# Attention by pairs of heads, each head on half of the array in plain fp32, in a kernel of two MoE layers around attention

**Trace summary.** How to read it: one execution, slowest core, us unless ns; L and a number is a source line. 1 busy time by engine, 2 the same in 40 slices (tenths; PEclk the granted TensorE clock), 3 DMA queues, 4 the chain that set the end, 5 groups by cost and what they waited for, 6 DMA issues and landing times.

```text
span 456.7 us, 6534 instructions; the slowest of 8 cores (452.3 to 456.7 us)
## 1 busy us (share of the span) xinstructions
PE 423.1 (93%) x2078; PEld 305.1 (67%) x2078; DVE 323.8 (71%) x705; ACT 291.4 (64%) x659; POOL 275.1 (60%) x227
## 2 busy tenths in 40 slices
PE   6896988999889999999999999999998799987997
PEld 3463656777557777777777777777776557765774
DVE  1493788758877767787688877777568974697555
ACT  3442552646547797799878888887888544443543
POOL 1228683568664466778756778877821857552652
PEclk9999897999999999999999999999999999998999
DMA  6911990000000000000000000202150030000000
GB/s 144 315 50 19 370 367 16 2 0 1 0 1 1 2 0 1 0 2 0 2 0 1 1 1 0 71 1 96 79 207 1 1 133 6 0 1 1 24 2 23
DMA packets 4866, 22.21 MB, mean 49 GB/s; under 512 B 1056, under 2 KB 1824, under 8 KB 4064
## 3 DMA queue, kind: packets, MB, share of 16 engines
q1 hardware_dynamic: 4256, 15.11, 10.2%
q0 software_dynamic: 576, 6.68, 4.1%
HBM read 14.58 MB, written 7.21 MB: 48 GB/s over the span
## 4 chain that ended last, share of the span: by engine, by line
PE 60%; DVE 9%; issue 4%; POOL 3%; ACT 2%; DVEq 0%; POOLq 0%; ACTq 0%
PE gate_or_scores L455 9%; PE up_or_transposed L668 7%; PE gate_or_scores L456 5%; PE gate_or_scores L457 5%; PE weights_or_heads L680 4%; PE weights_or_heads L682 4%; PE gate_or_scores L658 3%; PE out_ps L455 2%; PE out_ps L456 2%; PE out_ps L457 2%; PE qk_ps L455 2%; PE weights_or_heads L552 2%; PE qk_ps L457 1%; PE qk_ps L456 1%; PE up_or_transposed L455 1%
## 5 line engine op out<-in xcount | busy, mean ns | idle before, releaser
L1493 DVE TENSOR_REDUCE neg_max<-gate_or_scores 128x1 f32<-128x384 f32 (+1 forms) x127 | 58.7, 484 | 50.1 <-PE gate_or_scores L658 50.0
L967 ACT ACTIVATE stage<-gate_or_scores,neg_max 128x384 f32<-128x384 f32 (+1 forms) x127 | 66.7, 528 | 8.8 <-DVE neg_max L1493 5.7
L1089 POOL TENSOR_TENSOR hidden_lo<-hidden,hidden_hi 128x512 fp32r<-128x512 f32 x35 | 45.3, 1294 | 36.3 <-ACT hidden_hi L906 35.5
L975 ACT CAST e_cols_hi<-up_or_transposed 128x512 fp32r<-128x512 f32 (+1 forms) x96 | 49.3, 516 | 27.3 <-PE up_or_transposed L668 23.4
L1501 DVE TENSOR_TENSOR e_cols_lo<-up_or_transposed,e_cols_hi 128x512 fp32r<-128x512 f32 (+1 forms) x96 | 54.0, 590 | 3.9 <-ACT e_cols_hi L975 3.9
L901 ACT ACTIVATE hidden<-gate_or_scores 128x512 f32<-128x512 f32 x47 | 28.1, 597 | 42.5 <-PE gate_or_scores L457 42.4
L668 PE MATMUL up_or_transposed<-ident,stage 128*128 128x128 f32 x320 | 51.1, 275 | 0.5 <-ACT stage L967 0.5
L455 PE MATMUL gate_or_scores<-k_hi,q_hi 64*128 64x384 f32 (+1 forms) x127 | 48.7, 384 | 0.3 <-ACT stage L967 0.3
L1438 DVE TENSOR_TENSOR hidden<-hidden,up_or_transposed 128x512 f32<-128x512 f32 x47 | 32.0, 683 | 23.2 <-PE up_or_transposed L457 19.8
L680 PE MATMUL weights_or_heads<-e_cols_hi,w 128*128 128x512 f32 (+3 forms) x128 | 45.9, 358 | 1.1 <-ACT o_rest L991 0.7
L1175 POOL TENSOR_TENSOR rotated<-by_cos,swapped 128x512 f32<-128x512 f32 x32 | 42.2, 1319 | 2.5
(11 more groups left out here) (256 smaller groups left out, 1149.7 us busy)
## 6 DMA issues: line engine op xcount, KB each, us to landing
w_split_scratch<-w SPq DMA_DIRECT2D x1, 2304.0 KB, 16.2
w<-w_split_scratch POOLq DMA_DIRECT2D x1, 2304.0 KB, 9.9
stage<-in_w_attn SPq DMA_DIRECT2D x4, 512.0 KB, 8.4
w_split_scratch<-w SPq DMA_DIRECT2D x1, 1920.0 KB, 21.6
w<-w_split_scratch POOLq DMA_DIRECT2D x1, 1920.0 KB, 8.7
stage<-in_w_ffn SPq DMA_DIRECT2D x2, 768.0 KB, 11.3
w_split_scratch<-w SPq DMA_DIRECT2D x1, 1536.0 KB, 24.6
w<-w_split_scratch POOLq DMA_DIRECT2D x1, 1536.0 KB, 7.8
```

Of the source, the lines that this page charges most:

```text
L967: last = nc.scalar.activation(e_rows[n % 2][:, P_AT[j]:P_AT[j] + (j + 1) * P], s_bank(n, group)[:, S_AT[j]:S_AT[j] + (j + 1) * P], ACT.Exp ...
L975: copy(e_cols[n % 2][0][:, lo:hi], t_bank(n, part)[:, 0:hi - lo]).then_inc(t_hi_up, 1)
L1089: tt(lo[:], hidden_at(k)[:], hi[:].bitcast(F32), ALU.subtract).then_inc(lo_up, 1)
L1493: last = nc.vector.tensor_reduce(neg_max[n % 2][:, j:j + 1], s_bank(n, group)[:, S_AT[j]:S_AT[j] + (j + 1) * P], AX.X, ALU.max, negate=True)
```

**Old kernel.**

| measure | value |
|---|---|
| median of 3 runs | 458.89 us |
| profiled execution, its own time | 458.53 us |
| span of the slowest core in the profile | 456.7 us (cores: 452.3 to 456.7) |
| TensorE busy | 423.1 us, 93% |
| VectorE busy | 323.8 us, 71% |
| ScalarE busy | 291.4 us, 64% |
| GpSimd busy | 275.1 us, 60% |
| granted TensorE clock, mean of the core | 0.981 |

**Task.**

```python
x = x + 0.5 * ffn(layernorm(x))        # x: (16, 512, 128); ffn: 32 experts, 8 chosen per token, one shared
x = x + attention(layernorm(x))
x = x + 0.5 * ffn(layernorm(x))

def attention(x):                       # 16 heads of 64
    q, k, v = split(x @ W_qkv)          # W_qkv: (128, 3072)
    q, k = rotary(q), rotary(k)
    scores = where(tril, q @ k.T / 8, -1e9)      # (512, 512) per head
    return (softmax(scores) @ v) @ W_out         # W_out: (1024, 128)
```

**Patch.** Attention runs by pairs of heads (16 in all). Scores, weights times values, and the output projection become single plain fp32 products; the projections of q, k, v keep three passes. Scores of the even head use partitions 0 to 63, those of the odd head 64 to 127, issued in turn; weights times values write the even head to output partitions 0 to 63 and the odd head to 64 to 127. The mask is added first in a group instead of last. A pair has a bank per head and group, two groups in flight, and each group of the next pair stands at the head of one third of a pair's time, followed by two of the six transpose units of the present pair. Four units are copied out by ScalarE and two by VectorE; there are no low parts of weights, outputs, q, k, v or W_out. Each pair's reciprocals are written to memory and read back spread over partitions, and VectorE multiplies the output by them as it takes it from PSUM. The output projection comes in bursts of four pairs. Routing of the second layer's first sequence is finished within attention; the first expert layer prepares three weight pieces instead of four. The saved copy of the expert weights, brought back near the end of attention, is smaller: 8 of 17 steps instead of 17.

```diff
-        w_out = [sb(f"w_out_{p}", [P, HP * P], F32R) for p in ("hi", "lo")]
+        w_out = sb("w_out", [P, HP * P])
...
-        v = w[:, V_AT:].rearrange("p (f k a s d) -> p f k a s d", f=2, k=KB, a=HP // 2, s=4)
+        v = sb("v", [P, KB, HEADS, D])
...
-        e_cols = [[sb(f"e_cols{i}_{p}", [P, P_COLS], F32R) for p in ("hi", "lo")] for i in range(2)]
+        e_cols = [sb(f"e_cols{e}", [P, P_COLS]) for e in range(2)]
+        rows_odd = [sb(f"e_rows{e}", [P, P_COLS]) for e in range(2)]
+        e_rows = [rows_even, [rows[:] for rows in rows_odd]]
...
-        gate_ps = s_banks = [bank(f"gate_or_scores{i}") for i in range(2)]
-        up_ps = t_banks = [bank(f"up_or_transposed{i}") for i in range(2)]
-        wbc_ps = o_ps = bank("weights_or_heads")
-        out_ps, qk_ps, misc_ps = bank("out_ps"), bank("qk_ps"), bank("misc_ps")
-        norm_ps = (misc_ps, qk_ps, misc_ps, out_ps, out_ps, misc_ps)
...
+        gate_ps = [bank(f"gate_or_scores{i}") for i in range(2)]
+        up_ps = [bank(f"up_or_scores{i}") for i in range(2)]
+        wbc_ps, out_ps = bank("weights_or_transposed"), bank("out_or_transposed")
+        t_banks = (wbc_ps, out_ps)
+        qk_ps, misc_ps = bank("qk_ps"), bank("misc_ps")
+        o_ps = misc_ps
...
+        def v_half(blk, half):
+            return v[:, blk, half * HP:(half + 1) * HP, :]
+
+        def s_bank(m, group, e):
+            return (up_ps if (3 * m + group) % 2 else gate_ps)[e]
+
+        def exps_done(m, group):
+
+            return 2 * (3 * m + group + 1)
+
+        def unit(i):
+            return i % 2, i // 2
...
+                def spread_inverse(m):
+
+                    line = inv_dram[m % 2:m % 2 + 1, :]
+                    sp.wait_ge(inv_up, m + 1)
+                    with nc.allow_non_contiguous_dma("one value per row and tile"):
+                        sp.dma_start(line.rearrange("a (c q) -> (a q) c", q=P), inv_sum[m % 2][:]).then_inc(inv_out, 16)
+                    sp.wait_ge(inv_out, 16 * (m + 1))
+                    for e in range(2):
+                        sp.dma_start(inv_bc[m % 2][e * D:(e + 1) * D, :],
+                                     line[:, e * T:(e + 1) * T].broadcast_to([D, T])).then_inc(inv_in, 16)
...
-                def scores(n, group):
-                    e, par = n % 2, n // 2 % 2
-                    rows = slice(D * e, D * e + D)
-                    for j in S_GROUPS[group]:
-                        out = s_bank(n, group)[:, S_AT[j]:S_AT[j] + (j + 1) * P]
-                        mm3(out, [part[rows, j * P:(j + 1) * P] for part in qk[0][par]],
-                            [part[rows, 0:(j + 1) * P] for part in qk[1][par]],
-                            start=(j == S_GROUPS[group][0]), stop=False)
-                    diagonal = S_AT[S_GROUPS[group][0]] + S_GROUPS[group][0] * P
-                    width = P * len(S_GROUPS[group])
-                    nc.tensor.matmul(s_bank(n, group)[:, diagonal:diagonal + width], ident16[:],
-                                     mask16[:, 0:width], start=False, stop=True,
-                                     skip_group_check=True).then_inc(s_ps, 1)
-                def transposes(n, part):
-                    need(pe, t_lo_up, 3 * n + part - 1)
+                def scores(m, group):
+                    if group == 0:
+                        pe.wait_ge(rotated_up, 2 * m + 2)
+                    if m == 0 and group < 2:
+                        if group == 0:
+                            pe.wait_ge(silu_done, SEQS * STEPS)
+                        else:
+                            pe.wait_ge(up_used, SEQS * STEPS)
+                    else:
+                        pe.wait_ge(exp_up, exps_done(m, group - 2))
+                    js = S_GROUPS[group]
+                    diagonal, width = S_AT[js[0]] + js[0] * P, P * len(js)
+                    for e in range(2):
+                        nc.tensor.matmul(s_bank(m, group, e)[:, diagonal:diagonal + width], ident16[:],
+                                         mask16[:, 0:width], start=True, stop=False, skip_group_check=True)
+                    for j in js:
+                        for e in range(2):
+                            rows = slice(D * e, D * e + D)
+                            last = nc.tensor.matmul(s_bank(m, group, e)[:, S_AT[j]:S_AT[j] + (j + 1) * P],
+                                                    qk[0][m % 2][rows, j * P:(j + 1) * P],
+                                                    qk[1][m % 2][rows, 0:(j + 1) * P],
+                                                    start=False, stop=(j == js[-1]), skip_group_check=True)
+                            if j == js[-1]:
+                                last.then_inc(s_ps, 1)
+                def transposes(m, i):
+                    e, part = unit(i)
+                    pe.wait_ge(exp_up, exps_done(m, 2) - 1 + e)
+                    if i < 2:
+                        if m > 0:
+                            pe.wait_ge(e_dve, (UNITS - ON_ACT) * (m - 1) + i + 1)
+                        elif i == 0:
+                            pe.wait_ge(hidden_up, SEQS * PAIRS)
+                        else:
+                            pe.wait_ge(tile_done, SEQS)
+                    else:
+                        pe.wait_ge(e_act, ON_ACT * m + i - 1)
                     for k in BANKS[part]:
                         for j in range(k, KB):
                             at = T_AT[k] - part * T + (j - k) * P
-                            last = nc.tensor.transpose(t_bank(n, part)[:, at:at + P],
-                                                       e_rows[n % 2][:, P_AT[j] + k * P:P_AT[j] + (k + 1) * P],
+                            last = nc.tensor.transpose(t_banks[e][:, at:at + P],
+                                                       e_rows[m % 2][e][:, P_AT[j] + k * P:P_AT[j] + (k + 1) * P],
                                                        ident[:])
                     last.then_inc(t_ps, 1)
-                def attend(n, part):
-                    e, hp = n % 2, n // 2 % HP
-                    pe.wait_ge(t_lo_up, 3 * n + part + 1)
-                    for k in BANKS[part]:
-                        cols = slice(T_AT[k], T_AT[k] + T - k * P)
-                        both = v[:, hp // 4, k, hp % 4, 2 * e:2 * e + 2, :].rearrange("p s d -> p (s d)")
-                        nc.tensor.matmul(o_ps[:, k * P:T], both, e_cols[e][0][:, cols],
-                                         start=(k == 0), stop=False, skip_group_check=True)
-                        last = nc.tensor.matmul(o_ps[:, k * P:T], both, e_cols[e][1][:, cols],
-                                                start=False, stop=(k == 2), skip_group_check=True)
-                    if part == 2:
-                        last.then_inc(av_ps, 1)
+                def attend(m):
+                    b, hp = divmod(m, HP)
+                    need(pe, o_up, m)
+                    if hp % V_LEAD == 0:
+                        pe.wait_ge(v_up, 8 * b + hp + V_LEAD)
+                    for part in range(3):
+                        if part < 2:
+                            pe.wait_ge(e_act, ON_ACT * m + 2 * part + 2)
+                        else:
+                            pe.wait_ge(e_dve, (UNITS - ON_ACT) * (m + 1))
+                        for k in BANKS[part]:
+                            for e in range(2):
+                                cols = slice(T_AT[k], T_AT[k] + T - k * P)
+                                last = nc.tensor.matmul(o_ps[e * D:(e + 1) * D, k * P:T], v[:, k, 2 * hp + e, :],
+                                                        e_cols[e][:, cols], start=(k == 0), stop=(part == 2),
+                                                        skip_group_check=True)
+                                if part == 2:
+                                    last.then_inc(av_ps, 1)
+                def out_burst(q):
+                    if q == 0:
+                        pe.wait_ge(w_out_in, 16)
+                    pe.wait_ge(o_up, BURST * (q + 1))
+                    for i in range(BURST):
+                        hp = (BURST * q + i) % HP
+                        last = nc.tensor.matmul(misc_ps[:], w_out[:, hp * P:(hp + 1) * P], o_raw[:, hp, :],
+                                                start=(i == 0), stop=(i == BURST - 1), skip_group_check=True)
+                    last.then_inc(out_mm, 1)
...
+                def in_attention(m):
...
+                    if m % BURST == 0 and m > 0:
+                        out_burst(m // BURST - 1)
...
+                    if m == HEAD_PAIRS - 1:
+                        w_t_mm(2)
+                def head_pair(m):
+                    more, last = m + 1 < HEAD_PAIRS, m == HEAD_PAIRS - 1
+                    if more:
+                        scores(m + 1, 0)
+                    if last:
+                        gate_mm(GATES_AHEAD[0])
+                    if m + 2 < HEAD_PAIRS:
+                        project(2 * (m + 2))
```

(184 more changed lines are left out.)

631 lines of the change are left out of this document (179 added, 452 removed), and 4 rows, old and new, of the table PLAN.

**Predicted.** The prediction took TensorE to bound attention. From 458.9 us it took 24 for sixteen pairs, gave back 2 at the seams between stages, and took 4 for the second feed-forward layer: 433 us, range 413 to 463.

**After the run.** The edit cost 32.2% of the run time.

The changed kernel took 608.5 us (median of 4 runs, 604.44 to 614.65) against 459.25 us for the kernel before in the same comparison: a ratio of 1.322, 95% interval 1.314 to 1.330. The forecast was 433 us. The profiled execution took 609.52 us, with a span of 607.7 us on its slowest core.

A forecast was written before the change was run, and what follows sets the result against it.

The forecast's parts named there:

- TensorE as the limit: Attention stage: TensorE was taken as the limit, busy 159.7 of 160 us, against 135.9 for ScalarE, the next busiest.
- a saving of 1.5 us per pair: Attention, per pair of heads: shorter products, no broadcast of inverses, fewer array-shape changes; 24 us over sixteen pairs.
- a pair's values product: Attention, weights times values: plain fp32 with both heads at once on half arrays, from 2.2 to 2.15 us per pair.
- Its scores: Attention, score products of a pair: plain fp32 with both heads at once on half arrays, from 3.3 to 2.15 us.
- The second expert layer: Second feed-forward layer: starts with its routing done and fewer output projections, worth about 4 us.
- the 22 forecast net: Attention: 24 us saved over sixteen pairs, with 2 us given back at the seams between stages.
- the second rival: Attention, inverses' trip through memory: pair stays at 13 to 14 us, kernel 458 to 470; no separate chance, slower overall 0.23.
- the 11 us for the write: Inverses' trip through memory: 64 packets per engine at a mean 0.175 us each could take up to 11 us.
- The chance of slower, 0.23: Whole kernel: chance of ending slower, against 0.72 for faster and 0.05 for within half a per cent.
- halves that don't overlap: Attention, strongest rival: both products take 4.3 + 4.3 us per pair instead of 5.5; kernel 499 us; no separate chance.

**Why the prediction was wrong.**

**What cost the time.** The changed kernel writes the 1,024 reciprocals of each pair of heads to memory as 4-byte values side by side, the value of one partition next to that of another, and reads them back before VectorE may take the pair's output. On the slowest core that trip took 22.6 us in the mean, 13.6 for the write and 8.9 for the reads (on another core 16.6 and 5.9), and VectorE starts the next one only after the last has come back, so a pair took 23.4 us where it takes 12.3 without the trip. The difference, sixteen times, is the 178 us between 608.5 us, the changed kernel, and 430.0, the changed kernel without the trip. With the same bytes written as 128 rows of 32 bytes it took 429.9 us; with the same 1,024 packets of 4 bytes written 64 bytes apart, 435.5, against 636.2 for its control with the values side by side.

**TensorE as the limit, and its saving.** The prediction took attention to be bound by TensorE and forecast a saving of 1.5 us per pair, from 13.2 to 11.7. With the write as 32-byte rows it became 12.3. The two heads ran at once on their halves: a pair's values product took 2.3 us where 2.15 was forecast. Its scores, also forecast at 2.15, were mis-sized: from start to start the three groups took 1.06 + 0.84 + 0.86 = 2.76 us. But that is not why the pair took 12.3, for TensorE's busy time was 11.4 us per pair, less than the forecast 11.7; its other work had shrunk by more than forecast, and which part of it is open. The rest, 0.9 us per pair, is idle time, for which the forecast had nothing: over fifteen pairs some 7 us until VectorE had shuffled a projection for the rotation, 0.6 us each time, and 5.5 us once, at 310 to 315 us near the end of attention, until VectorE had copied transposed weights. The kernel before had 0.3 us of idle time in 160.

**The second expert layer.** Forecast as worth 4 us, it was worth 11: from the last product of weights and values to the end there are 104.4 us in the kernel before (352.3 to 456.7) and 93.5 with the 32-byte rows (334.6 to 428.1). Attention itself, from its first transpose, went from 214.4 to 194.6 us, 20 against the 22 forecast net, and it began 2 us later. So 433 us is near what the kernel takes without the slow write, 429.9 us, but in part by luck, as the sum of a saving a little too large and one too small.

**The step that failed.** It is the price of the trip through memory. The sum that gave 433 us had no term for it. The prediction named it as the second rival, with up to 11 us for the write and 2 to 3 for the reads, so that "the pair would stay at 13 to 14 us" and the kernel take 458 to 470. By that price the trip alone would be longer than the 11.7 us to which the pair was forecast to fall, yet the forecast left it out. And the price was too low: the write took 13.6 us and the reads 8.9, with 0.8 us more between the output taken and the next write, and the pair took 23.4. The code closes a loop (reciprocal, write, reads, output taken, next reciprocal), so every microsecond of it above 12.3 is added sixteen times. That the 11 us for the write lay near 13.6 was luck: they came from the mean time of the kernel's packets, most of them far larger than 4 bytes, and 1,024 packets of 4 bytes took only 5.4 us when they lay apart. The reads were priced as if nothing held them up; beside the small writes side by side they took 4 to 17 us, beside the 32-byte rows 2.9. The chance of slower, 0.23, was mostly for halves that don't overlap, and they did overlap.

**Hiding the wait.** With the division moved one pair later, so that VectorE no longer waits for the trip in each pair, the kernel took 551.9 us: the writes then followed each other, 17.3 us each in the mean over all cores, against 15.0 in the changed kernel. SyncE waits for a write before it starts the next one, so order alone could not mend a write that is longer than a pair.

**The granted clock.** It fell to 0.77 in the mean of attention, between the levels of 1.2 and 2.4 GHz. TensorE stood idle for 7 to 14 us in nearly every pair; from 256 to 262 us, behind an idle stretch of 10.6 us, the clock was 0.50 (1.2 GHz) and passes of 512 columns started 0.43 us apart; from 268 to 274 us, when TensorE had worked again, it was 1.00 and they started 0.24 us apart. With the write as rows of 32 bytes it was 0.98 over 146 to 330 us of that run, with the same products on half arrays. It was a consequence, not a cause of its own.

**What stays open.** Why small values side by side are slow was not parted further: packets that share one unit of memory and must be written one behind the other, or the writes of a core, or of all cores, crowding a narrow stretch of it (the spaced values also cover 64 KB in place of 4 KB). No run had fewer than eight cores at it. The Trainium skill states ("DMA: Bandwidth & Descriptors", Specifications) that a transfer under 512 bytes is done as read-modify-write. By that rule the spaced and the adjacent packets are of one kind, and 5.4 us for 1,024 spaced ones show that this alone is not the price; that neighbours wait for each other's read-modify-write would fit the runs, but was only argued. The same page (Rules for kernel authors) says that a strided last dimension becomes one descriptor per element, and here the trace agrees: the 32-byte rows have 14,336 fewer packets under 512 bytes than the changed kernel (3,824 against 18,160), which is 16 x (1,024 - 128). The spaced write, its control, the 32-byte rows and the 8-byte packets are measurements of time, each of one run: in all of them the reads bring back ones or values in another order, so no kernel here is both right in its values and faster than the one before.

**What to carry to other kernels.**

When a change puts a trip through memory between two uses of an in-order engine, follow the loop until it closes, add write, reads and issue, and set the sum against the period of the stage; it counts in full above that period, once per turn. Write small results so that what one partition writes lies together: on the slowest cores 128 rows of 32 bytes landed in 1.4 us in the median, and 1,024 values interleaved over partitions took 13.6 in the mean. The read must then restore the order, and what that costs was not run here. When a latency is read from one core's chain, don't take it as fixed: look at the other cores (12.8 to 17.4 us for the mean of the same write), and set the chain's shares against the times of issue.

**What the runs showed of the hardware.**

- 1,024 writes of 4 bytes per core, all eight cores at it: 8 to 19.5 us when side by side, by core 12.8 to 17.4 in the mean; 64 bytes apart, by core 3.0 to 5.5; 512 of 8 bytes side by side, by core 4.1 to 7.8; 128 of 32 bytes 1.8 to 1.9. (From SyncE's issue of the write to its issue of the reads; each kernel one execution.)
- Slow small writes go with slow reads: reads of the same 2 x 128 KB took 2.9 us beside 32-byte rows, 3.6 us beside spaced writes, and up to 16 us beside adjacent ones, also where they fetched a row that nobody wrote. Within one execution one core had slow writes (18 us) with quick reads (3 us), another quicker writes (12 us) with slow reads (8 us).
- Plain fp32 products on two halves of the array overlap, although each is two records issued one after the other: by columns (64 partitions out) 16 records of two heads' values product take 2.3 us, against an estimate of 4.3 us if one after the other and 2.15 if they overlapped in full; by rows (64 partitions in) two heads' scores take 2.76 us, against the same 4.3 and 2.15.
